# Routing stage of a fused transformer kernel: groups picked by MAX8, running totals fed back by a product, x split on VectorE, VectorE's operations interleaved

### What is the reference?

```
scores = sigmoid(x @ gate_weight.T)                # x: normalised tokens, 64 experts in 8 groups
sfc = scores + e_bias
group_scores = top_k(sfc.reshape(T, 8, 8), 2)[0].sum(-1)
gidx = top_k(group_scores, 4)                      # ties: the lower group
tmp = where(group chosen, sfc, 0)
topk_idx = top_k(tmp, 8); topk_w = scores[topk_idx]; topk_w = 2.5 * topk_w / (topk_w.sum() + 1e-20)
pos = place of each token in its expert's list     # 256 places for each expert
out = h + experts(x)[weighted] + silu(x @ shared_gate.T) * (x @ shared_up.T) @ shared_down.T
```

### Which lines change?

The ranking of the groups by pairwise comparisons goes; MAX8 takes the largest eight of twelve values (eight group scores and four large sentinels), so that a replacement marks the four best groups, and four masking operations use the marks. The running totals on GpSimd go; the last row of the counts is copied by ScalarE and fed back to the next count by a product with a matrix that picks the last row. The counts are copied by ScalarE, without the limit of 512. The low part of x is made on VectorE. The weights are scaled when an expert uses them, from a column that is stored with x. VectorE's order is interleaved: h, statistics and means of step s+2, the split of s+1 and the result of s-1 stand between the operations that choose for s. The gate's product has a semaphore of its own, so silu starts before the up product is done. The first round is peeled from the loops of VectorE and ScalarE.

```diff
-XW = D + E
+XW = D + E + 4
...
-            def split_x(s, par):
-
-                pool.wait_ge(hi_ready, done(s))
-                pool.sem_inc(k.pool_waited, 1)
-                pool.wait_ge(up_mm, done(2 * s - 3))
-                pool.sem_inc(k.pool_waited, 1)
-                nc.gpsimd.tensor_tensor(xT_lo[par][:, :, :].rearrange("p c n -> p (c n)"),
-                                        xT[par][:, :, :].rearrange("p c n -> p (c n)"),
-                                        xT_hi[par][:, :, :].bitcast(F32).rearrange("p c n -> p (c n)"),
-                                        ALU.subtract).then_inc(split_done, 1)
-
-            def weights(s, slot):
-
-                w = x[slot][:, :, D:XW]
+            def weight_scale(s, slot):
+
                 pool.wait_ge(weighted, done(s))
                 pool.sem_inc(k.pool_waited, 1)
                 ch.link(nc.gpsimd.tensor_scalar(wsum[:, :], wsum[:, :], 1e-20, None, ALU.add))
-                ch.link(nc.gpsimd.tensor_scalar(w, w, SCALE, None, ALU.mult))
                 ch.link(nc.gpsimd.tensor_tensor(winv[:, :], wsum[:, :], k.cols[:, 6:7].to_broadcast([P, QT]), ALU.pow))
-                nc.gpsimd.tensor_tensor(w, w, winv[:, :].unsqueeze(2).to_broadcast([P, QT, E]), ALU.mult).then_inc(rows_ready, 1)
-
-            def totals(s):
-
-                pool.wait_ge(chosen, done(s))
-                pool.sem_inc(k.pool_waited, 1)
-                pool.wait_ge(counts_mm, done(s))
-                pool.sem_inc(k.pool_waited, 1)
-                for t in range(QT - 1):
-                    ch.link(nc.gpsimd.tensor_tensor(before[:, :], before[:, :], sel[:, t * E:(t + 1) * E], ALU.add))
-                nc.gpsimd.tensor_tensor(before[:, :], before[:, :], sel[:, (QT - 1) * E:QT * E], ALU.add).then_inc(total_ready, 1)
+                nc.gpsimd.tensor_scalar(x[slot][:, :, D + E], winv[:, :], SCALE, None, ALU.mult).then_inc(rows_ready, 1)
 
...
-                for ps, o in ((gate_ps, 0), (up_ps, D)):
+                for ps, o, ready in ((gate_ps, 0, gate_mm), (up_ps, D, up_mm)):
                     for n, (w, moving) in enumerate(parts):
                         if f == 0 and o == 0 and n == 2:
-                            pe.wait_ge(split_done, done(s))
+                            pe.wait_ge(lo_ready, done(s))
                         for c in range(DH):
                             mm = nc.tensor.matmul(ps[:, :], w[:, c, o + f * P:o + (f + 1) * P], moving[:, c, :],
                                                   start=n == 0 and c == 0, stop=n == 2 and c == DH - 1)
-                mm.then_inc(up_mm, 1)
+                    mm.then_inc(ready, 1)
 
...
             def count(s):
 
                 pe.wait_ge(chosen, done(s))
-                pe.wait_ge(total_ready, done(s - 1))
                 pe.wait_ge(counted, done(s - 1))
-                for t in range(QT):
-                    to = count_ps[:, t * E:(t + 1) * E]
-                    nc.tensor.matmul(to, k.ones, before[:, :], start=True, stop=False)
-                    for u in range(t):
-                        nc.tensor.matmul(to, k.ones, sel[:, u * E:(u + 1) * E], start=False, stop=False)
-                    mm = nc.tensor.matmul(to, k.tri, sel[:, t * E:(t + 1) * E], start=False, stop=True)
+                tiles = count_ps[:, 0:QE].rearrange("p (t e) -> p t e", t=QT)
+                nc.tensor.matmul(tiles, k.last_row, base[:, :].unsqueeze(1).to_broadcast([P, QT, E]), start=True, stop=False)
+                for u in range(QT - 1):
+                    nc.tensor.matmul(tiles[:, u + 1:, :], k.ones,
+                                     sel[:, u * E:(u + 1) * E].unsqueeze(1).to_broadcast([P, QT - 1 - u, E]),
+                                     start=False, stop=False)
+                mm = nc.tensor.matmul(count_ps[:, 0:QE], k.tri, sel[:, :], start=False, stop=True)
                 mm.then_inc(counts_mm, 1)
...
             def score(s, par):
                 act.wait_ge(route_mm, done(s))
-                act.wait_ge(rows_ready, done(s - 2))
+                act.wait_ge(weighted, done(s - 2))
                 nc.scalar.activation(scores[par][:, :], route_ps[:, 0:QE], ACT.Sigmoid).then_inc(scores_ready, 1)
 
                 nc.scalar.activation(silu_table[:, :], k.cols[:, 4:5], ACT.Silu)
 
             def silu_fn(s, f):
-                act.wait_ge(up_mm, done(s * 2 + f))
+                act.wait_ge(gate_mm, done(s * 2 + f))
                 act.wait_ge(hidden_ready, done(s * 2 + (f - 2)))
                 nc.scalar.activation(silu[f][:, :], gate_ps[:, :], ACT.Silu).then_inc(silu_done, 1)
+
+            def count_copy(s):
+                act.wait_ge(counts_mm, done(s))
+                nc.scalar.activation(base[:, :], count_ps[:, QE - E:QE], ACT.Copy)
+                to = k.counts[:, 1:1 + E * TILES].rearrange("p (e t) -> p t e", e=E)[:, bass.ds(s * QT, QT), :]
+                nc.scalar.activation(to, count_ps[:, 0:QE].rearrange("p (t e) -> p t e", t=QT), ACT.Copy).then_inc(counted, 1)
 
             def body(i, c, left=STEPS):
                 s, nxt = ROUND * i + c, (c + 1) % 2
                 silu_fn(s, 1)
+                if not (isinstance(s, int) and s == 0):
+                    count_copy(s - 1)
                 if left > 1:
                     turn_copy(s + 1, nxt)
                 if left > 2:
...
+            def h_half(s, slot, b):
+                if b == 0:
+                    dve.wait_ge(low_mm, done(s))
+                ins = tt(h[slot][:, 2 * b:2 * b + 2, :].rearrange("p t n -> p (t n)"), low_ps[:, b, :],
+                         k.z[:, bass.ds(s * QT * D + b * 2 * D, 2 * D)], ALU.add)
+                if b == 1:
+                    ins.then_inc(h_ready, 1)
+                else:
+                    ch.mark(ins)
+
+            def stat(s, slot, t):
+                if t == 0:
+                    dve.wait_ge(h_ready, done(s))
+                return ch.mark(nc.vector.bn_stats(stats[:, t, :], h[slot][:, t, :]))
+
+            def means(s):
                 dve.wait_ge(rstd_ready, done(s - 1))
-                for b in range(2):
-                    ch.mark(tt(h[slot][:, 2 * b:2 * b + 2, :].rearrange("p t n -> p (t n)"), low_ps[:, b, :],
-                               k.z[:, bass.ds(s * QT * D + b * 2 * D, 2 * D)], ALU.add))
-                ch.reach(ch.n)
-                for t in range(QT):
-                    ins = nc.vector.bn_stats(stats[:, t, :], h[slot][:, t, :])
-                    if t == 0:
-                        ins.then_inc(h_ready, 1)
-                    else:
-                        ch.mark(ins)
-                ch.reach(ch.n)
                 for t in range(QT):
                     ins = nc.vector.bn_aggr(mv[:, t, :], stats[:, t, :])
                 ins.then_inc(var_ready, 1)
 
-            def rank_groups(s, par):
-
+            def act_mul(s, par, f):
+
+                dve.wait_ge(silu_done, done(s * 2 + f))
+                dve.wait_ge(up_mm, done(s * 2 + f))
+                dve.wait_ge(down_mm, done(s - 2))
+                tt(hidden[par][:, f, :], up_ps[:, :], silu[f][:, :], ALU.mult).then_inc(hidden_ready, 1)
+
+            def split(s, par):
+
+                dve.wait_ge(hi_ready, done(s))
+                dve.wait_ge(up_mm, done(2 * s - 3))
+                tt(xT_lo[par][:, :, :].rearrange("p c n -> p (c n)"), xT[par][:, :, :].rearrange("p c n -> p (c n)"),
+                   xT_hi[par][:, :, :].bitcast(F32).rearrange("p c n -> p (c n)"), ALU.subtract).then_inc(lo_ready, 1)
+
+            def result(s, slot, par, b, stored):
+                if b == 0:
+                    dve.wait_ge(down_mm, done(s))
+                    dve.wait_ge(out_stored[par], stored)
+                ins = tt(res[par][:, 2 * b:2 * b + 2, :].rearrange("p t n -> p (t n)"), x_ps[:, b, :],
+                         h[slot][:, 2 * b:2 * b + 2, :].rearrange("p t n -> p (t n)"), ALU.add)
+                if b == 1:
+                    ins.then_inc(out_ready, 1)
+
+            def body(i, c, left=STEPS):
+                s, par, ahead = ROUND * i + c, c % 2, (c + 2) % ROUND
+                first = isinstance(s, int) and s == 0
                 dve.wait_ge(scores_ready, done(s))
-                ch.link(tt(biased[:, :].rearrange("p (t e) -> p t e", t=QT), scores[par][:, :].rearrange("p (t e) -> p t e", t=QT),
-                           bias[:, :].unsqueeze(1).to_broadcast([P, QT, E]), ALU.add))
-
+                at = ch.mark(tt(by_tile(biased[:, :]), by_tile(scores[par][:, :]),
+                                bias[:, :].unsqueeze(1).to_broadcast([P, QT, E]), ALU.add))
+                for b in range(2):
+                    if not first:
+                        result(s - 1, (c - 1) % ROUND, 1 - par, b, 32 * i + 16 * ((c + 1) // 2))
+                ch.reach(at)
                 v = biased[:, :].rearrange("p (g a) -> p g a", a=2)
                 ch.mark(tt(m1[:, :], v[:, :, 0], v[:, :, 1], ALU.max))
-                ch.link(tt(n1[:, :], v[:, :, 0], v[:, :, 1], ALU.min))
```

(240 more changed lines are left out.)

### What did one profiled run look like?

The page is one execution under the profiler, slowest core; times in us unless marked ns, Lnnn a source line. Parts: engine busy times, 40 slices in busy tenths (PEclk is TensorE's granted clock), DMA queues, the critical chain, the costliest instruction groups (busy, mean ns, idle before and its releaser), DMA issues. The chain is left out here.

```text
span 1280.0 us, 19517 instructions
## 1 busy us (share of the span) xinstructions
PE 961.1 (75%) x5392; PEld 793.5 (62%) x5392; DVE 787.5 (62%) x2147; ACT 503.4 (39%) x1229; POOL 643.5 (50%) x628
## 2 busy tenths in 40 slices
PE   4888379998869998698888888276775767576661
PEld 3887367777658887476766777154554555455441
DVE  5666469999917777389999999643333333334310
ACT  4222356666515555354445444022232322232221
POOL 2120677666210000235444444367777877878784
PEclk9899589999989999699999998678788788878886
DMA  6001344233010000012211122467777777877873
GB/s 199 34 33 49 99 134 138 82 84 92 4 29 1 0 0 1 9 38 75 74 65 50 69 75 75 135 122 148 136 150 148 150 141 145 150 147 140 154 133 43
DMA packets 65372, 113.60 MB, mean 89 GB/s; under 512 B 8196, under 2 KB 44548, under 8 KB 65336
## 3 DMA queue, kind: packets, MB, share of 16 engines
q0 software_dynamic: 29776, 54.81, 23.8%
q1 hardware_dynamic: 35560, 58.37, 14.3%
HBM read 73.04 MB, written 40.11 MB: 88 GB/s over the span
## 5 line engine op out<-in xcount | busy, mean ns | idle before, releaser
L1527 POOL DMA_INDIRECT out_rows<-e_y,e_si x128 | 204.6, 1598 | 64.5 <-issue 49.1
L695 DVE SCALAR_TENSOR_TENSOR b_conv<-b_high,bw_dw,b_conv 128x232 f32<-128x232 f32 x384 | 173.3, 522 | 15.6 <-ACT b_conv L613 15.6
L1513 POOL DMA_INDIRECT e_x<-token_rows,e_gi x128 | 137.5, 1074 | 50.0 <-issue 38.8
L1578 PE MATMUL e_ps_x<-const,e_x 128*128 128x128 f32 x256 | 50.1, 328 | 132.1 <-DMA e_x<-token_rows,e_gi 131.9
L1578 PEld LDWEIGHTS e_ps_x<-const,e_x 128*128 128x128 f32 x256 | 33.3, 163 | 155.1 <-DMA e_x<-token_rows,e_gi 124.1
L1637 ACT ACTIVATE e_xT<-e_ps_x 128x512 f32<-128x512 f32 x64 | 38.2, 597 | 198.9 <-PE e_ps_x L1578 198.9
L1735 DVE TENSOR_TENSOR e_hidden<-e_ps_up,e_gate 128x256 f32<-128x256 f32 x64 | 27.2, 425 | 127.1 <-PE e_ps_up L1589 82.1
L471 POOL DMA_INDIRECT b_rows<-code_table,b_tile_idx x64 | 84.7, 1324 | 38.0 <-POOL b_tile_idx L467 27.1
L1598 PE MATMUL e_ps_down<-e_w,e_hidden 128*128 128x256 f32 x256 | 94.7, 505 | 3.4 <-DVE e_hidden L1735 2.9
L1653 ACT ACTIVATE e_y<-e_ps_down,e_wcol 128x256 f32<-128x256 f32 x128 | 53.7, 470 | 91.2 <-DMA out_rows<-e_y,e_si 58.0
L1589 PE MATMUL e_ps_gate<-e_xT,e_w 128*128 128x256 f32 x256 | 86.5, 472 | 0.7 <-ACT e_xT L1637 0.7
(11 more groups left out here) (196 smaller groups left out, 2446.5 us busy)
## 6 DMA issues: line engine op xcount, KB each, us to landing
e_w<-in_experts SPq DMA_DIRECT2D x64, 384.0 KB, 4.0
token_rows<-d_x SPq DMA_DIRECT2D x16, 640.0 KB, 3.3
out_rows<-d_res SPq DMA_DIRECT2D x16, 512.0 KB, 4.2
code_table<-z SPq DMA_DIRECT2D x16, 256.0 KB, 2.0
z<-in_tok_W SPq DMA_DIRECT2D x2, 1024.0 KB, 6.8
z<-in_codes_T SPq DMA_DIRECT2D x4, 512.0 KB, 9.6
e_x<-token_rows,e_gi POOLq DMA_INDIRECT x128, 4.3
out_rows<-e_y,e_si POOLq DMA_INDIRECT x128
```

What stands on the lines that cost most here:

```text
L695: ins = nc.vector.scalar_tensor_tensor(out=acc, in0=high[par][:, c, r, :, :, tap:tap + HIGH].rearrange("p u q l -> p (u q) l"), scalar=dw[ ...
L1513: nc.gpsimd.indirect_dma_start(x[slot][:, hf, :], None, k.token_rows[:, :], bass.IndirectOffsetOnAxis(ap=gi[slot][:, hf:hf + 1], axis=0), ...
L1527: nc.gpsimd.indirect_dma_start(out[:, :], bass.IndirectOffsetOnAxis(ap=si[c % ROUND][:, hf:hf + 1], axis=0), y[par][:, hf, :], None, bound ...
L1578: mm = nc.tensor.transpose(x_ps[par][:, h * CAP + hf * P:h * CAP + (hf + 1) * P], x[slot][:, hf, h * P:(h + 1) * P], k.ident)
```

### How long did it take before?

| | |
|---|---|
| measured time | 1282.83 us |
| span of the profiled execution | 1280.0 us |
| TensorE (PE) busy | 961.1 us, 75% |
| VectorE (DVE) busy | 787.5 us, 62% |
| ScalarE (ACT) busy | 503.4 us, 39% |
| GpSimd (POOL) busy | 643.5 us, 50% |
| 560 to 640 us, in stage d: DVE / PE / POOL / ACT busy | 77.36 / 68.68 / 40.37 / 37.32 us of 80, clock granted to TensorE 1.00 |

### Did it help?

Run time went up by 2.2%.

The changed kernel takes 1309.66 us (median of four runs, 1305.84 to 1314.06), the one before 1282.82 us beside it (four runs, 1275.75 to 1282.84). The ratio is 1.0217, with a 95% interval of 1.0196 to 1.0238: slower by 2.2%, and whether by more than 2% the interval leaves open. The profiled execution took 1305.84 us (span 1304.0 us, before 1280.0 us).

A forecast was written before the change was run, and what follows sets the result against it. VectorE's sum was taken to bound the 17.04 us routing step; 13.4 us of work plus 6.6 us of wait made 20.0 us. Fourteen steps (+42 us) and the last two (-6 us) gave +36 us: 1319 us, range 1304 to 1334.

The forecast's parts named there:

- this wait (6.6 us): Routing stage: VectorE stands still about 6.6 us a step, with 1.9 us of work against an 8.42 us means-to-silu chain.
- VectorE's own work: Routing step: VectorE's operations, after savings, additions and filled gaps, fall to about 13.4 us.
- the way in which the prediction said it could end faster, 1241 us: Routing stage: ScalarE's chain hides the wait, 16 x 2.6 us less; faster by over 0.2% was given 0.08.
- TensorE's own step at 14.4 us: Routing stage: TensorE's step without waits, 17.04 less 2.66 us, which bounds the step if VectorE's wait is hidden.
- 20.0 us a step, +42 us over fourteen steps: Routing steps with means: 13.4 us of VectorE work plus 6.6 us of wait, 3.0 us more than before.
- MAX8 and the replacement on the groups: VectorE in the routing step: these added operations cost 1.15 us, estimated by the same ones on 64 columns.
- masking in four pieces: VectorE in the routing step: masking in four pieces adds 0.25 us.
- The split: VectorE in the routing step: splitting x there adds an estimated 1.2 us, twice a 128x512 product.
- the 0.7 us that were allowed: VectorE in the routing step: some 0.7 us of dependency gaps would be filled by the interleaving.
- That a lower clock would add to the time: TensorE in the routing stage: a lower granted clock in its new pauses would add time; no size given.
- +36 us by 42 - 6: Whole kernel: fourteen routing steps with means add 42 us, the last two without them save 6 us.
- forecast at -3 each: Last two routing steps, which have no means: each gains about 3 us, -6 us together.

### Why was the prediction right, and where its sizes were off?

**The cause.** The changed kernel is slower because its VectorE computes the means of step s+2 (the layernorm's mean and variance) late, behind the masking, while ScalarE still normalises s+2 before it makes the scores and the silu of s+1. VectorE needs that silu 1.9 us after the means, and it comes 8.16 us after them, so VectorE stands for 6.3 to 6.5 us in each steady step: the step grew from 17.04 us to 18.8. The prediction named this chain and this wait (6.6 us). Three kernels show it. With only ScalarE's order turned round, so that the silu stands ahead of the normalisation, the same kernel takes 1237.1 us instead of 1309.66. With only VectorE's statistics and means put back to the head of the body it takes 1254.07 us. And the kernel before with nothing changed but the place of the means takes 1363.36 us instead of 1281.78, with a wait of 7.55 us a step. The last two are single runs, whose differences (55.6 and 81.6 us) are far beyond the 8.2 us over which the changed kernel's runs spread.

**The rule beside it.** The Trainium skill, page "PSUM — Partial Sum Buffer", section "Engine vs sequencer instructions", states that the queues of ScalarE, VectorE and GpSimd are strictly first in, first out. The traces agree: the gate's product that the silu needs was done at 590.2 us and the silu ran at 595.7, behind a normalisation that had waited 4.95 us for GpSimd, and turning the two round moved the kernel by 72.6 us.

**What the change saves is real.** The forecast said that VectorE's own work would fall from 17.04 us a step to about 13.4; it fell to 12.43. Freed of the wait, the change gains 45 us (1237.1 against 1281.78), and TensorE then bounds the step at 13.73 us, busy for 14.00 of 14 us. This is the way in which the prediction said it could end faster, 1241 us; it took one more edit. That the two numbers are so close is luck. The prediction put TensorE's own step at 14.4 us, 17.04 less 2.66 of waits; the trace before shows waits of 1.40 and 0.91 us in that step, not 2.66, and TensorE took 13.73. A jump back, which the prediction had not priced, then cost 11 us.

**The term that was mis-sized.** Predicted were 20.0 us a step, +42 us over fourteen steps; an ordinary step measured 18.8. Of the 1.2 us, 0.2 are the wait (6.34 and not 6.6) and 1.0 is VectorE's own work, 12.4 and not 13.4 us: MAX8 and the replacement on the groups take 0.83 us from start to start (priced at 1.15 by the same operations on 64 columns, which took 1.55 before; the step from 1.55 to 1.15 is not given), and masking in four pieces takes 0.54 against 0.46 in one (priced at +0.25). The split took 1.13 to the next start (1.2). The rest, some 0.4 us, is what is left over: by the sum, more of the gaps behind dependent operations were filled than the 0.7 us that were allowed; it was not measured by itself.

**What partly made up for it.** Two costs were not forecast. VectorE stood for 6.27 us once, at its jump back; with the loop written out this wait is gone and the kernel takes 1300.57 us. And three steps of 19.9 us, in which TensorE's second up product came late, add 1.1 us each, 3.4 in all: behind a pause of 3.3 to 3.8 us TensorE was granted 0.50 (1.2 GHz) there, for 5.4 us in one of them, where an ordinary step had 0.50 for 2.7 us. That a lower clock would add to the time the prediction had said, without a price. So the sum was +36 us by 42 - 6, and measured are +26.8 us (1309.66 against 1282.82). In the two profiled executions, 24.0 us apart, the fourteen steps give +35.5 us and the two last steps, without means, -6.6 (-0.7 and -5.9, forecast at -3 each); the stretch ahead of the first step gives -4.9, which no run explains. That the time fell into the range of 1304 to 1334 us is in part luck: with the jump's wait alone taken away it is 1300.57.

**Rivals that fell.** That TensorE's lower granted clock (1.00 before in 560 to 640 us, 0.89 after) made the stage slow: in the ordinary steps VectorE waits for the silu, and the silu for the normalisation, not for TensorE; in the kernel with ScalarE's order turned round TensorE is busy without a pause and 1.00 is granted again in that stretch. The lower clock cost the 3.4 us of the three steps above. That the copies of the counts (0.22 and 1.37 us on ScalarE) or the split on VectorE (1.22 us) cost it: all are in the kernel of 1237.1 us.

### What carries over to other kernels?

Before an operation is moved within an engine's order, follow its result through every engine until it comes back to the first one, and compare the length of that chain (here 8.2 to 8.4 us) with the work that the engine still has in between (10.16 us before, 1.9 us after); the difference is the new wait. The chain can have branches: where GpSimd's split stood behind the same means, a second one ended 1.0 us later. An operation's size says nothing of this: 0.38 us of work, moved, cost 81.6 us. Where one engine's order is changed for the sake of gaps, look at the order of the engines that consume its results too. Here either could be mended, and putting first on ScalarE what was needed soonest gave the shorter time, 1237.1 us against 1254.07.

### What did the runs show of the hardware?

A jump back can cost a wait that no semaphore explains. It was 6.27 us on VectorE in the changed kernel and 6.51 us in the kernel with the means put back. In the faster kernel with ScalarE's order turned round it was 5.24 us, but there it cost more: TensorE paused for 3.63 us, its granted clock was 0.68 from 661 to 668 us and 0.62 from 668 to 680 us where it had been 1.00 (means over both levels; from 668 to 677 us it was 0.50, or 1.2 GHz, and the routing product took 3.52 us there, 1.89 in an ordinary step), and the step took 679.20 - 654.42 = 24.78 us instead of 13.73. VectorE's timeline of that kernel:

```profile
654.42 0.69 DVE L1292 TENSOR_TENSOR d_hidden<-d_ps_up,d_silu 128x512 f32<-128x512 f32 x1 [1.47 <-PE d_ps_up L1158]
...
661.13 0.43 DVE L1292 TENSOR_TENSOR d_biased<-d_scores,bias 128x256 f32<-128x256 f32 x1 [5.24 <-issue]
...
679.20 0.69 DVE L1292 TENSOR_TENSOR d_hidden<-d_ps_up,d_silu 128x512 f32<-128x512 f32 x1 [7.22 <-PE d_ps_up L1158]
```

The same stretches with the busy time of PE, PEld, DVE, ACT and POOL; the granted clock is the third number from the end:

```profile
654.00:661.00 7.00, 5.18 (x27) 3.99 (x25) 1.44 (x3) 3.56 (x7) 1.50 (x3) 1.00 0.27 95
661.00:668.00 7.00, 4.45 (x15) 3.51 (x16) 6.87 (x32) 3.22 (x3) 0.00 (x0) 0.68 0.22 78
668.00:680.00 12.00, 12.00 (x43) 10.27 (x42) 4.71 (x27) 4.04 (x8) 1.69 (x4) 0.62 0.00 0
```

The wait at the jump comes first, the pauses of TensorE and its lower clock behind it. The Trainium skill, page "Runtime: NRT & Kernel Launch", section "Instruction fetch mechanics", states that a taken branch to a place outside the two pages of instructions at hand makes the engine wait for a fetch. The wait at the jump and its absence when the loop is written out agree with it, and so does the queue that the profile calls "instruction". From 690 to 705 us it moved three packets in the changed kernel, near 694.1, 697.7 and 700.1 us, the first two within VectorE's wait (693.3 to 699.5 us), and one packet in the kernel with the loop written out:

```profile
q14 instruction: 3, 0.02, 0.6%
q14 instruction: 1, 0.01, 0.2%
```

Which engine a packet is for, the profile does not say. The kernel before jumps back too, twice, and shows no such wait; around its jumps (611 to 626 and 678 to 694 us) that queue moved nothing. Why its loop was spared, no run here shows.
